# A transformer layer on eight cores: statistics three tiles ahead, table scatters and routing spread over blocks

### What is the reference?

```python
# x: (8, 2048, 1024); 8 heads of 128; 8 experts of width 2048, top 2, and one shared expert
x = x + attn(layernorm(x))          # rotary q, k; causal softmax(q k / 128); output product
h = layernorm(x)
logits = h @ router_w.T + experts_bias
rw, sel = top_k(logits, 2); rw = softmax(rw)
moe = sum over the two chosen experts e of rw_e * ((silu(h @ w1[e]) * (h @ w3[e])) @ w2[e])
x = x + moe + (silu(h @ sw1) * (h @ sw3)) @ sw2
```

### What does the change do?

The statistics buffers grow from two tiles to four, and VectorE makes the statistics of tile v + 3 ahead of its eviction of tile v. One cast fewer is issued in the first stage, so all later ones move by one. The routing steps are the same instructions cut into pieces that stand between the products of blocks 8, 9 and 10; the rank product stands earlier in block 9. The scatters stand in blocks 10 to 13, eight in each, and need only the slot steps of the routing; the first gather of rows stands in block 14.

```diff
-    stat = sb("stat", 2 * 12, F32)
-    mv = sb("mv", 2 * 2, F32)
-    lnp = sb("lnp", 2 * 3, F32)
+    stat = sb("stat", 4 * 12, F32)
+    mv = sb("mv", 4 * 2, F32)
+    lnp = sb("lnp", 4 * 3, F32)
...
+    RT_SLOT = 36
...
     def pool_ln(e, g):
...
-        if g >= 2:
-            e.wait_ge(xn_act, g - 1)
+        if g >= 4:
+            e.wait_ge(xn_act, g - 3)
...
         for g in range(NTT):
             pool_ln(e, g)
-            if g % 4 == 3:
+            if g in (7, 11, 15):
                 pool_precast(e, npc)
...
-            if n == 11:
+            if n == 10:
                 e.wait_ge(init_d, 48)
-                e.wait_ge(rt, RT_IDX)
-                for tt in range(NTT):
-                    for k in range(2):
-                        e.indirect_dma_start(
...
+                e.wait_ge(rt, RT_SLOT)
+            if 10 <= n < 14:
+                for i in range(8 * (n - 10), 8 * (n - 9)):
+                    e.indirect_dma_start(
...
-            if n == 13:
+            if n == 14:
                 e.wait_ge(ld_tb, 16)
...
             if n == NSH - 1:
+                e.wait_ge(rt, RT_IDX)
                 e.wait_ge(precast, 16 * NE * 4)
...
     def dve_stats(e, g):
...
-        if g >= 2:
-            e.wait_ge(ln_pl, 3 * (g - 1))
+        if g >= 4:
+            e.wait_ge(ln_pl, 3 * (g - 3))
...
     def dve_prog(e):
-        for tt in range(NTT + 1):
-            if tt < NTT:
-                dve_stats(e, tt)
-            if tt > 0:
-                v = tt - 1
-                e.wait_ge(v_pe, 2 * v + 1)
-                e.tensor_copy(va[:, v, 0:4, 0:128],
...
+        for tt in range(3):
+            dve_stats(e, tt)
+        for v in range(NTT):
+            if v + 3 < NTT:
+                dve_stats(e, v + 3)
+            e.wait_ge(v_pe, 2 * v + 1)
+            e.tensor_copy(va[:, v, 0:4, 0:128],
...
+            if n == 8:
+                dve_route_top(e, 0, 0)
+            if n == 10:
+                dve_route_slot(e)
             dve_mul(e, n, 1)
             if n > 0:
                 dve_y(e, n - 1)
             dve_tev(e, n, 0)
+            if n == 8:
+                dve_route_hot(e, 0, 0)
+            if n == 10:
+                dve_route_blk(e)
             dve_mul(e, n, 2)
...
             if n == 8:
-                dve_route1(e)
+                dve_route_top(e, 1, 7)
+            if n == 9:
+                dve_route_pack(e)
+            if n == 10:
+                dve_route_idx(e)
             dve_mul(e, n, 3)
             dve_tev(e, n, 2)
+            if n == 8:
+                dve_route_hot(e, 1, 7)
             if n == 9:
-                dve_route2(e)
+                dve_route_cum(e)
```

More of the change, by code:

```diff
@@ L300, in pool_ln @@
     def pool_ln(e, g):
-        p = lnp[:, (g % 2) * 3:(g % 2) * 3 + 3]
-        m = mv[:, (g % 2) * 2:(g % 2) * 2 + 2]
+        p = lnp[:, (g % 4) * 3:(g % 4) * 3 + 3]
+        m = mv[:, (g % 4) * 2:(g % 4) * 2 + 2]
         e.wait_ge(ln_ag, g + 1)
-        if g >= 2:
-            e.wait_ge(xn_act, g - 1)
+        if g >= 4:
+            e.wait_ge(xn_act, g - 3)
         e.tensor_scalar_add(p[:, 0:1], m[:, 1:2], EPS).then_inc(ln_pl, 1)
@@ L427, in pool_prog @@
                 npc += 1
-            if n == 11:
+            if n == 10:
                 e.wait_ge(init_d, 48)
-                e.wait_ge(rt, RT_IDX)
-                for tt in range(NTT):
-                    for k in range(2):
-                        e.indirect_dma_start(
-                            out=tb_d, out_offset=bass.IndirectOffsetOnAxis(ap=slot_i[:, 2 * tt + k:2 * tt + k + 1], axis=0),
-                            in_=pk[:, (2 * tt + k) * 2:(2 * tt + k) * 2 + 2], in_offset=None,
-                            bounds_check=lims, oob_is_err=True).then_inc(sc_tb, 16)
-            if n == 13:
+                e.wait_ge(rt, RT_SLOT)
+            if 10 <= n < 14:
+                for i in range(8 * (n - 10), 8 * (n - 9)):
+                    e.indirect_dma_start(
+                        out=tb_d, out_offset=bass.IndirectOffsetOnAxis(ap=slot_i[:, i:i + 1], axis=0),
+                        in_=pk[:, 2 * i:2 * i + 2], in_offset=None,
+                        bounds_check=lims, oob_is_err=True).then_inc(sc_tb, 16)
+            if n == 14:
                 e.wait_ge(ld_tb, 16)
@@ L720, in pe_prog @@
                 pe_xt(e, n + 1 - NSH)
+            if n == 9:
+                pe_rank(e)
             pe_a(e, n, 2)
@@ L731, in pe_prog @@
                 pe_lt(e, 2 * n + 2)
-            if n == 9:
-                pe_rank(e)
         pe_t(e, NBLK - 1, 3)
@@ L737, in dve_stats @@
     def dve_stats(e, g):
-        st = stat[:, (g % 2) * 12:(g % 2) * 12 + 12]
+        st = stat[:, (g % 4) * 12:(g % 4) * 12 + 12]
         if g < NTT:
@@ L747, in dve_stats @@
         e.wait_ge(ln_st, 2 * g + 2)
-        e.bn_aggr(mv[:, (g % 2) * 2:(g % 2) * 2 + 2], st).then_inc(ln_ag, 1)
+        e.bn_aggr(mv[:, (g % 4) * 2:(g % 4) * 2 + 2], st).then_inc(ln_ag, 1)
     def dve_cos(e, r):
@@ L841, in bce @@
         return t.rearrange("p (o x) -> p o x", o=1).broadcast_to([128, 16, 8])
[L843 to L869, removed]
@@ L871, in dve_route2, with dve_route_top @@
-    def dve_route2(e):
-        n8, nb, ca, cb8 = (r_e[:, i * 8:(i + 1) * 8] for i in range(4))
+    def dve_route_top(e, rnd, k):
+        src = lg if rnd == 0 else r_oh2
+        if rnd == 0:
+            e.wait_ge(lg_ev, 16)
+        else:
+            e.wait_ge(rt, k)
+        e.tensor_reduce(rm(rnd), r3(src), AX.X, ALU.max).then_inc(rt, 1)
+        e.wait_ge(rt, k + 1)
+        e.tensor_tensor(r3(r_c), r3(src), bc8(rm(rnd)), ALU.is_equal).then_inc(rt, 1)
+        e.wait_ge(rt, k + 2)
+        e.tensor_tensor(r3(r_c), r3(r_c), bce(w8), ALU.mult).then_inc(rt, 1)
@@ new lines, in dve_route_hot @@
+    def dve_route_hot(e, rnd, k):
+        oh = r_oh1 if rnd == 0 else r_oh2
+        e.wait_ge(rt, k + 3)
+        e.tensor_reduce(rm(2), r3(r_c), AX.X, ALU.max).then_inc(rt, 1)
+        e.wait_ge(rt, k + 4)
+        e.tensor_scalar_max(rm(2), rm(2), 1.0).then_inc(rt, 1)
+        e.wait_ge(rt, k + 5)
+        e.tensor_tensor(r3(oh), r3(r_c), bc8(rm(2)), ALU.is_equal).then_inc(rt, 1)
+        e.wait_ge(rt, k + 6)
+        if rnd == 0:
+            e.scalar_tensor_tensor(r_oh2[:, :], r_oh1[:, :], NEG, lg[:, :], ALU.mult, ALU.add).then_inc(rt, 1)
+        else:
+            e.tensor_sub(rm(3), rm(0), rm(1)).then_inc(rt, 1)
+            e.tensor_add(r_sel[:, :], r_oh1[:, :], r_oh2[:, :]).then_inc(rt, 1)
@@ L873, in dve_route2, with dve_route_pack @@
+    n8, nb, ca, cb8 = (r_e[:, i * 8:(i + 1) * 8] for i in range(4))
+    ea, eb2, sk = (r_b[:, i * NB:(i + 1) * NB] for i in range(3))
+    def dve_route_pack(e):
         k = RT_SEL
@@ L876, in dve_route2 @@
         pk4 = pk[:, :].rearrange("p (t k c) -> p t k c", t=16, k=2)
+        pkf = pk[:, :].bitcast(F32).rearrange("p (t k c) -> p t k c", t=16, k=2)
         e.tensor_copy(n8, ps[3][:, 128:136]).then_inc(rt, 1)
@@ L879, in dve_route2 @@
         e.tensor_copy(pk4[:, :, 1, 0], ci[:, :]).then_inc(rt, 1)
-        pkf = pk[:, :].bitcast(F32).rearrange("p (t k c) -> p t k c", t=16, k=2)
         e.tensor_copy(pkf[:, :, 0, 1], rm(4)).then_inc(rt, 1)
         e.tensor_copy(pkf[:, :, 1, 1], rm(5)).then_inc(rt, 1)
-        k += 5
-        e.wait_ge(rt, k)
+        e.wait_ge(rt, k + 5)
         e.tensor_tensor(r_c[:, :].rearrange("p (x j) -> p x j", j=16),
@@ L887, in dve_route2, with dve_route_cum @@
                         thr.rearrange("p (o j) -> p o j", o=1).broadcast_to([128, 8, 16]), ALU.is_gt).then_inc(rt, 1)
-        e.wait_ge(rt, k + 1)
+        e.wait_ge(rt, k + 6)
         e.tensor_reduce(nb, r_c[:, :].rearrange("p (x j) -> p x j", j=16), AX.X, ALU.add).then_inc(rt, 1)
-        k += 2
+    def dve_route_cum(e):
+        k = RT_SEL + 7
         for sh, src, dst in ((1, nb, ca), (2, ca, cb8), (4, cb8, ca)):
@@ L895, in dve_route2, with dve_route_slot, dve_route_blk @@
             k += 2
+    def dve_route_slot(e):
+        k = RT_SEL + 13
+        sl2 = slot_i[:, :].rearrange("p (t k) -> p t k", k=2)
         e.wait_ge(rt, k)
         e.tensor_sub(cb8, ca, nb).then_inc(rt, 1)
-        k += 1
-        e.wait_ge(rt, k)
+        e.wait_ge(rt, k + 1)
         e.scalar_tensor_tensor(r3(r_c), bce(cb8), 128.0, ps[3][:, 0:128].rearrange("p (t x) -> p t x", x=8),
                                ALU.mult, ALU.add).then_inc(rt, 1)
-        k += 1
-        e.wait_ge(rt, k)
+        e.wait_ge(rt, k + 2)
         e.tensor_mul(r_oh1[:, :], r_oh1[:, :], r_c[:, :]).then_inc(rt, 1)
         e.tensor_mul(r_oh2[:, :], r_oh2[:, :], r_c[:, :]).then_inc(rt, 1)
-        k += 2
-        sl2 = slot_i[:, :].rearrange("p (t k) -> p t k", k=2)
-        e.wait_ge(rt, k)
+        e.wait_ge(rt, k + 4)
         e.tensor_reduce(rm(0), r3(r_oh1), AX.X, ALU.add).then_inc(rt, 1)
         e.tensor_reduce(rm(1), r3(r_oh2), AX.X, ALU.add).then_inc(rt, 1)
-        k += 2
-        e.wait_ge(rt, k)
+        e.wait_ge(rt, k + 6)
```

(18 more changed lines are left out.)

### Where does the old version spend its time?

The page is one execution under the profiler, slowest core; times in us unless marked ns, Lnnn a source line. Parts: engine busy times, 40 slices in busy tenths (PEclk is TensorE's granted clock), DMA queues, the critical chain, the costliest instruction groups (busy, mean ns, idle before and its releaser), DMA issues.

```text
span 2053.2 us, 30250 instructions; the slowest of 8 cores (1982.2 to 2053.2 us)
## 1 busy us (share of the span) xinstructions
PE 1751.0 (85%) x9704; PEld 839.3 (41%) x9704; DVE 496.6 (24%) x1012; ACT 508.7 (25%) x784; POOL 765.8 (37%) x827
## 2 busy tenths in 40 slices
PE   3556888888677999985978989898989889997997
PEld 1222444444333444441434434343444444443443
DVE  1222344443222332320211212121211112121221
ACT  1222566666421222110111111111111111111111
POOL 1114444545100111024024535454544445453553
PEclk9889999999988999997989989999999999998999
DMA  9964999788999999993185484848284857448122
GB/s 204 169 109 57 122 114 113 95 99 103 144 206 161 166 170 173 122 108 40 32 209 91 128 170 125 183 127 183 44 229 80 221 88 230 79 142 166 32 32 31
DMA packets 105954, 261.47 MB, mean 127 GB/s; under 512 B 55904, under 2 KB 56032, under 8 KB 103728
## 3 DMA queue, kind: packets, MB, share of 16 engines
q0 software_dynamic: 90912, 229.10, 66.2%
q1 hardware_dynamic: 14896, 30.45, 5.1%
HBM read 860.68 MB, written 109.39 MB: 472 GB/s over the span
## 4 chain that ended last, share of the span: by engine, by line
PE 68%; DMA 13%; issue 7%; DVE 4%; ACT 3%; POOL 2%; another core or an unknown queue 1%; DVEq 0%; POOLq 0%; ACTq 0%
PE ps L588 17%; PE ps L587 17%; PE ps L615 15%; DMA w2v<-w,wvo 9%; PE ps L483 4%; DMA w13s<-w13b,wvo 3%; PE ps L526 3%; PE ps L657 3%; PE ps L548 3%; PE ps L598 2%; ACT al L1038 2%; PE ps L511 2%; DMA wvo<-wv 1%; DVE al L783 1%
## 5 line engine op out<-in xcount | busy, mean ns | idle before, releaser
L615 PE MATMUL ps<-w2v,al 128*128 128x512 bf16 x1760 | 426.3, 399 | 110.3 <-DMA w2v<-w,wvo 66.1
L587 PE MATMUL ps<-w13s,xr 128*128 128x512 bf16 x1248 | 479.0, 384 | 18.9 <-DMA w13s<-w13b,wvo 18.2
L588 PE MATMUL ps<-w13s,xr 128*128 128x512 bf16 x1248 | 477.6, 383 | 0.0
L366 POOL DMA_INDIRECT w2v<-w,wvo x312 | 311.5, 998 | 161.8 <-PE ps L588 78.4
L810 DVE TENSOR_TENSOR al<-ps,al 128x512 bf16<-128x512 f32 x220 | 152.0, 691 | 706.5 <-ACT al L1046 663.6
L1046 ACT ACTIVATE al<-ps 128x512 bf16<-128x512 f32 x220 | 131.3, 597 | 754.7 <-PE ps L588 675.3
L615 PEld LDWEIGHTS ps<-w2v,al 128*128 128x128 bf16 x1760 | 173.3, 101 | 348.1 <-issue 166.5
L587 PE MATMUL ps<-w13s,al 128*128 128x512 bf16 x512 | 199.8, 390 | 7.7 <-DMA w13s<-w 7.6
L1038 ACT ACTIVATE al<-ps,negm 128x512 bf16<-128x512 f32 (+1 forms) x320 | 188.5, 622 | 71.9 <-PE ps L511 29.8
L588 PE MATMUL ps<-w13s,al 128*128 128x512 bf16 x512 | 199.3, 389 | 0.0
L587 PEld LDWEIGHTS ps<-w13s,xr 128*128 128x128 bf16 x1248 | 123.7, 99 | 152.8 <-issue 26.8
(11 more groups left out here) (122 smaller groups left out, 1496.2 us busy)
## 6 DMA issues: line engine op xcount, KB each, us to landing
w13b<-w POOLq DMA_DIRECT2D x32, 2048.0 KB
ot<-x SPq DMA_DIRECT2D x16, 512.0 KB, 19.4
xr<-x SPq DMA_DIRECT2D x16, 512.0 KB, 13.7
w13s<-w POOLq DMA_DIRECT2D x4, 2048.0 KB, 57.7
out<-xr SPq DMA_DIRECT2D x16, 512.0 KB, 15.0
out<-al POOLq DMA_DIRECT2D x16, 512.0 KB
w2v<-w,wvo POOLq DMA_INDIRECT x312
w2v<-w POOLq DMA_DIRECT2D x8, 512.0 KB, 66.7
```

Source lines behind the costliest of these rows:

```text
L366: e.indirect_dma_start(out=w2_s[:, j * 2048:(j + 1) * 2048], out_offset=None, in_=w2_d[0:NE * 1024, :], in_offset=bass.IndirectOffsetOnAxi ...
L587: e.matmul(ps[cc % 2], xs[:, kc * 128:(kc + 1) * 128], w13[:, w:w + 512], start=kc == 0, stop=kc == KC - 1)
L588: mm = e.matmul(ps[4 + cc % 2], xs[:, kc * 128:(kc + 1) * 128], w13[:, w + 512:w + 1024], start=kc == 0, stop=kc == KC - 1)
L615: mm = e.matmul(ps[6 + hf], eoT[n % 2][:, hc * 128:(hc + 1) * 128], w2_s[:, w:w + 512], start=hc == 0, stop=hc == 15)
```

### How long did it take before?

| | |
|---|---|
| Median of 3 runs | 2038.18 us (2034.03 to 2049.48) |
| The profiled execution, its own time | 2054.8 us |
| Its span, slowest core (7) | 2053.2 us |
| Spans of the 8 cores | 1982.2 to 2053.2 us |
| TensorE busy | 1751.0 us (85%) |
| VectorE, ScalarE, GpSimd busy | 496.6, 508.7, 765.8 us |
| Chain that ended last | TensorE 68%, DMA 13%, issue 7%, VectorE 4%, ScalarE 3% |

### Did it help?

The edit saved 3.8% of the run time.

The changed kernel takes 1962.01 us (median of 4 runs, 1951.5 to 1973.16) against 2043.83 us before in the same comparison: a ratio of 0.9616, 95% interval 0.9535 to 0.9697. The prediction was 1965, counted from the 2038.18 us on record before the result; the fall it forecast was 73 us, the measured one 81.8. In some executions of every kernel one die runs at a lower granted clock and the time is some per cent longer; a ratio with an interval leaves these out.

A forecast was written before the change was run, and what follows sets the result against it. The prediction took the first stage as bound by a loop through four engines, not throughput, and the tail by TensorE's waits. Sum: 2038 - 70 - 25 - 8 + 30 = 1965 us, range 1935 to 2000 (8 times in 10).

The forecast's parts named there:

- The first stage was a loop of waits: First stage: statistics made three tiles ahead leave the four-engine loop; 5 to 6 us a tile instead of 10.2, 70 us saved.
- Eight scatters a block: Tail blocks with scatters: eight a block end before TensorE's instructions run dry, saving 25 us of 29.
- Routing in parts: Tail blocks with routing: cutting it up gives about 6 of 6.3 us, and a little in the first part's block: 8.
- The DMA would take 30 us back: After the shortened front: engines stay full with shared weights and casts; 30 us return as later waits for weights or output buffers.
- The way to the other side: Whole kernel: DMA backlog takes back 70 us, four scatter bursts stall TensorE about 12 us each; 2046 us, no separate chance.

### Why was the prediction right, and where it was not?

The main cause of the gain is the first stage. Run alone on the kernel before, the statistics three tiles ahead (with their one cast fewer) took it to 2001.6 us where the kernel before took 2063.7 on the same chip, 0.970; the full change stands at 0.9616 (0.9535 to 0.9697). The first stage itself fell from 152.0 to 70.5 us, mean of the cores. The two halves of the change do not add up: the statistics alone took 62 us off, the routing and scatters alone 45, and both together 82 in their own comparison.

- **The first stage was a loop of waits, to be opened by making the statistics early: 70 us.** Right in mechanism, sized too small: 152.0 us fell to 70.5 (mean of the cores), 81.5 us. I had put 5 to 6 us a tile; it was 4.4 on average and 3.90 in the steady part. Before, each product of 16 matrix steps took 5.27 us, with TensorE idle 3.7 us ahead of each tile's transposes, and the mean granted clock of the stage was 0.84 on the slowest core (0.68 to 0.84 over the eight), a mix of its two levels, 1.2 and 2.4 GHz. Afterwards it was 1.00, the higher level throughout, and the product took 3.6 us. In windows of 150 and 70 us on the slowest core TensorE's idle time fell from 59.5 to 5.4 us and its busy time, for the same products, from 90.6 to 64.6. The loop thus cost twice: some 54 us in waiting and 26 in the clock that the waits took away. The Trainium skill, page "TensorE: Matmul & The Clock Gate", section "Part 1: The HAM clock gate", says that the clock is set by how busy TensorE has been. These two clocks agree, but it is not the whole account: with the statistics alone, one core kept 0.83 through the stage while busy 76.95 of 78.00 us.
- **Eight scatters a block would end before TensorE's instructions run dry: 25 us saved.** This step failed. With the change, the slowest core's blocks with eight scatters took 31.4, 31.5, 30.7 and 30.0 us instead of 21.6; four stalls of 8 to 10 us replaced one of about 29. The stall begins while the first eight are being issued: ScalarE stands still with its input ready after the fourth, and TensorE, which needs what follows from it, runs out of work 2 us before the eight are over. A burst of eight is not ridden out. Undoing the spreading alone, with all else of the change kept, left the stretch from block 8 to block 16 at 207.5 us against 206.2 (means of the cores of one trace each; 206.8 in a second trace of the changed kernel): spreading was worth 1 us there, not 25. Leaving the scatters out brought it to 190.5.
- **Why the spreading gave so little in the full change is settled only in part.** With the routing and scatter edits alone, on the first stage as it was, it did pay: 2018.3 us against 2063.7, 0.9813 (0.9751 to 0.9874), with stalls of 6 to 18 us on four cores where a burst of 32 gives 26 to 37. With the first stage shortened as well they were 18 to 37 us on four cores in one trace and 8 to 16 on three cores in another. But in that second trace the cores without a stall waited 12 to 22 us for the gathered rows: the last scatters landed 16 to 23 us after their issue, against 4 to 8 with the first stage as it was. The spread form thus ends its table later, and a core pays by stalling, by waiting, or by both. A full DMA is not enough to explain the late landing, as its share was 0.33 over the 22.7 us of the longest one. Why the stall's size and the landing differ so much was not found.
- **Routing in parts: 8 us.** Right in size: on cores without a stall, blocks 8 and 9 together took 51.9 us before and 44.2 after, 7.7 saved. Not all of it lay where it was expected: the block with routing's first part stayed at 23.1 us (23.2 before), and the 2.4 us beside the 5.3 of the second part came in the block behind that one. On the slowest core it had taken 24.5 us without a wait, at a clock of 0.89.
- **The DMA would take 30 us back.** Right in mechanism, sized too large: 13.7 us came back between the attention's end and block 0, and 19.7 in a second trace of the changed kernel, on another chip. The DMA share of the attention rose from 0.90 to 1.01, and the shared expert's weights landed 72.9 us after issue instead of 57.7. With the three casts of the first stage moved to the end, that stretch took 66.6 us where the changed kernel took 83.5 on the same chip (77.5 in the first trace): it was the casts issued ahead of the weights. Whether they hold them back by their place in the queue or by their share of the full DMA was not separated. The Trainium skill, page "DMA: Bandwidth & Descriptors", section "SWDGE vs HWDGE vs iDMA", states that only one queue is allocated for transfers issued from GpSimd; the landing times (61.2 us with three casts fewer ahead, 72.9 and 76.9 with them) agree with one line in which weights wait behind casts.
- **The sum came out near by luck of signs.** Forecast: -70 - 25 - 8 + 30 = -73. Means of the cores from one trace before and one after: -81.5 in the first stage, +0.8 in the attention, +13.7 before block 0, -3.5 up to block 8, -5.2 from block 8 to 16 (routing's 7.7 in it, so the scatters and the fuller DMA together are +2.5), +0.6 to the end: -75.1. The first stage was undersized by 11.5 and the give-back oversized by 16.3, and the two together covered the 25 that the scatters did not bring and the 2.5 that they and the fuller DMA cost.
- **The way to the other side** (the DMA takes back all 70 us, and each of the four bursts stalls TensorE about 12 us) had both its pieces half true: the scatters did stall TensorE once a burst, by 8 to 10 us each on the slowest core, but the DMA gave back 14 of the 81.5 us and not all.

### What carries over to other kernels?

When a stage runs slower than every engine in it, look for the one instruction that stands in program order behind another engine's result but does not need it; the gain then is the wait and also the clock that the wait cost. Before counting such a gain in full, add up the DMA work that the longer stage was hiding: here the share went from 0.80 and 0.90 to 1.01, and a part of the gain came back at the next load. Cutting a burst of small transfers into pieces is not sure to save anything (some 9 us of the mean with the old first stage, 1 with the new): measure the whole burst's price by leaving it out first, and ask when the last piece lands.

### What did the runs show of the hardware that was not expected?

While GpSimd issues indirect scatters of 8 bytes a row, ScalarE can stand still with its input ready, and the engines that need its result stop behind it. Timeline of the changed kernel, slowest core, first of the four bursts:

```profile
816.00 1.11 POOL L434 DMA_INDIRECT tb<-wvo  x1 [0.27 <-issue]
...
819.85 0.39 PE L600 MATMUL ps<-cb,al 128*128 128x128 bf16 x4
...
824.92 0.98 POOL L434 DMA_INDIRECT tb<-wvo  x1 [0.27 <-issue]
829.08 0.60 ACT L1066 ACTIVATE al<-ps 128x512 bf16<-128x512 f32 x1 [12.00 <-remote]
...
829.85 0.69 DVE L812 TENSOR_TENSOR al<-ps,al 128x512 bf16<-128x512 f32 x1 [9.29 <-remote]
...
831.01 0.58 PE L600 MATMUL ps<-cb,al 128*128 128x128 bf16 x4 [7.33 <-DVE al L819]
```

TensorE had passed the products that ScalarE's activation needs when it came to the transposes at 819.85, yet the activation starts at 829.08, 3 us after the last of the eight scatters was issued. The profile names no releaser in this core for it. TensorE's own stop, 7.33 us, is a wait for VectorE's copy, and that stands behind the same activation. In the second burst VectorE too left a ready copy standing, for 2.94 us, and the profile names no releaser there either:

```profile
862.68 0.42 DVE L819 COPY al<-ps 128x512 bf16<-128x512 bf16 x1 [2.94 <-remote]
```

In five traces (the kernel before, the changed one, the first-stage edits alone, the routing and scatter edits alone, the changed kernel with one burst) it was cores 4 to 7 and no other; in the second trace of the changed kernel, on another chip, cores 0, 1 and 3 (and core 2 by 1.4 us) and no other; with the first stage's casts moved to the end, on that chip too, cores of both dies. A core that is spared takes exactly 21.6 us a block while it issues the same scatters. Window of core 0 of the changed kernel's first trace, one block with its eight scatters in the 9.57 us of GpSimd:

```profile
828.10:849.70 21.60, 21.60 (x114) 10.26 (x113) 4.78 (x9) 2.98 (x5) 9.57 (x10) 1.00 1.06 102
```

One burst of 32 cost 26 to 37 us on each of 12 stalled cores in three traces. What picks the die, and what ScalarE and VectorE wait for, was not found. Instructions that arrive late are one candidate that no run tested: the page of the changed kernel counts 89 packets on a DMA queue of instructions.
